# Pairing GpSimd's products by C in a selective-scan kernel, with the first B product and a dt product moved to the chunk's end

### What does this kernel compute?

```python
def step(h, inp):                       # selective scan over time, in both branches
    dt_t, B_t, C_t, u_t = inp
    dA = jnp.exp(dt_t[..., None] * A)
    h = dA * h + (dt_t * u_t)[..., None] * B_t[:, None, :]
    return (h, jnp.einsum('bdn,bn->bd', h, C_t))
...
y = ys.transpose(1, 0, 2) + u * D_skip  # u = silu(conv(x)), dt = softplus(...)
return y * jax.nn.silu(z) @ W_out.T
...
x = x + _L0_conv_ref(_gn(x), ...)       # low-rank convolution
x = x + _L1_conv_ref(_gn(x), ...)       # two scans (two channel orders), layer norms, projection
x = x + _L2_conv_ref(_gn(x), ...)       # depthwise 5x5
x = x + _L3_conv_ref(_gn(x), ...)       # four directional passes
```

### What does the change do?

GpSimd multiplies the states of two units by C in one instruction, at the even slots, and the semaphore s_hc counts pairs. The B product of unit 1 and the product dt u move to slot 7 of the chunk before. VectorE makes silu of z at slot 1 instead of slot 0, and ScalarE its last step after the next decay. The store of dt is issued at the end of the queue's loop instead of the head of its next turn.

```diff
--- before.py
+++ after.py
@@ -461,7 +461,7 @@
 C_ROWS = slice(3 * STATE_ROWS, 4 * STATE_ROWS)
 POOL_FIRST, POOL_EVERY, POOL_N = 1, 3, 3
 POOL_UNITS = tuple(POOL_FIRST + POOL_EVERY * i for i in range(POOL_N))
-POOL_AT = {0: (0, POOL_UNITS[0]), 2: (0, POOL_UNITS[1]), 4: (0, POOL_UNITS[2])}
+POOL_AT = {2: (0, POOL_UNITS[1]), 4: (0, POOL_UNITS[2]), 7: (1, POOL_UNITS[0])}
 SPREAD_AT = {0: ((0, 4), (0, 2)), 2: ((0, 7),), 6: ((1, 0),), 7: ((1, 1),)}
 SPREAD_ORDER = (0, 1, 4, 2, 3, 7, 5, 6)
 VECTOR_UNITS = tuple(u for u in range(UNITS_M) if u not in POOL_UNITS)
@@ -701,17 +701,23 @@
         at = DA_AT + dg * T1
         return pairs[gu % 2][:, at + 1:at + T1]
 
-    def times_c(eng, gu, signal):
+    def pairs_done(eng, gu):
+
+        ge(eng, s_hc, (gu + 1) // 2)
+
+    def times_c(eng, gu, n, signal):
+
         if gu < 0:
             return
-        g = gu // HALF_UNITS
-        eng.wait_ge(s_scan, gu + 1)
+        g, u, slot = gu // HALF_UNITS, gu % UNITS_M, gu % 4
+        eng.wait_ge(s_scan, gu + n)
         if gu % HALF_UNITS == 0 or signal is s_last:
             eng.wait_ge(s_cld[g % C_SLOTS], C_LOAD * (g // C_SLOTS + 1))
 
         ge(eng, s_sum, (gu - 4) // 2 + 1)
-        eng.tensor_tensor(HC[:, gu % 4, :, :], HS[:, gu % UNITS_M, :, 1:],
-                          CS[:, g % C_SLOTS, gu % HALF_UNITS, :].unsqueeze(1).to_broadcast([P, DG, T]), ALU.mult).then_inc(signal, 1)
+        rows = CS[:, g % C_SLOTS, gu % HALF_UNITS:gu % HALF_UNITS + n, :]
+        eng.tensor_tensor(HC[:, slot:slot + n, :, :], HS[:, u:u + n, :, 1:],
+                          rows.unsqueeze(2).to_broadcast([P, n, DG, T]), ALU.mult).then_inc(signal, 1)
 
     def sync(sp):
         def load_xs(k):
@@ -738,7 +744,7 @@
             g = 2 * k + half
             sp.wait_ge(s_cst, 16 * (k + 1))
 
-            ge(sp, s_hc, HALF_UNITS * (g - C_SLOTS + 1))
+            pairs_done(sp, HALF_UNITS * (g - C_SLOTS + 1))
             for n in range(NB):
                 at = n * UNITS_M + half * HALF_UNITS
                 rows = c_dram[k % 2, at:at + HALF_UNITS].rearrange("u t -> (u t)")
@@ -777,12 +783,12 @@
         spread(1)
         for j in range(J):
             if j > 0:
-                store_dd(j + 1)
                 spread(j + 1)
             store_c(j + 1)
             spread_c(j + 1, 0)
             spread_c(j + 1, 1)
             load_xs(j + 4)
+            store_dd(j + 2)
 
     def tensor(pe):
         def uz(k):
@@ -867,7 +873,7 @@
 
         def add_states(pair):
 
-            pe.wait_ge(s_hc, min(2 * pair + 2, GU - 1))
+            pairs_done(pe, 2 * pair + 2)
             if 2 * pair + 2 == GU:
                 pe.wait_ge(s_last, 1)
             for q in range(QUADS):
@@ -1095,9 +1101,10 @@
                     silu_log(j + 2, 1)
                     silu_sigmoid(j + 2, 0)
                     copy_b(gu + 4)
-                    silu_sigmoid(j + 2, 1)
                 put_in(gu + 1)
                 decay(gu + 1)
+                if u == 0:
+                    silu_sigmoid(j + 2, 1)
                 if u == 1:
                     dt_raw(j + 2)
                 if u == 2:
@@ -1123,16 +1130,16 @@
         out_copy(J - 1)
 
     def vector(v):
-        def silus(k):
+        def silu(k, n):
 
             if k >= J:
                 return
 
             ge(v, s_sum, NG * (k - U_SLOTS) + 1)
             ge(v, s_yg, k - Z_SLOTS + 1)
-            for n, (to, bias) in enumerate(((U[:, k % U_SLOTS, :], conv_bias[:, 0:1]), (SZ[:, k % Z_SLOTS, :], vcol[:, 1:2]))):
-                v.wait_ge(s_sg, 2 * k + n + 1)
-                nc.vector.scalar_tensor_tensor(to, UZ[n][:, 0:T], bias, SE[:, n, :], ALU.add, ALU.mult).then_inc(s_silu, 1)
+            v.wait_ge(s_sg, 2 * k + n + 1)
+            to, bias = ((U[:, k % U_SLOTS, :], conv_bias[:, 0:1]), (SZ[:, k % Z_SLOTS, :], vcol[:, 1:2]))[n]
+            nc.vector.scalar_tensor_tensor(to, UZ[n][:, 0:T], bias, SE[:, n, :], ALU.add, ALU.mult).then_inc(s_silu, 1)
 
         def silu_denominators(k):
 
@@ -1172,7 +1179,7 @@
             v.wait_ge(s_da, gu + 1)
             v.wait_ge(*((s_dbp, on_pool(gu) + 1) if u in POOL_UNITS else (s_db, on_vector(gu) + 1)))
 
-            ge(v, s_hc, gu - UNITS_M + 1)
+            pairs_done(v, gu - UNITS_M + 1)
 
             ge(v, s_keep, 2 * min(k, J - B) - (u < HALF_UNITS and k <= J - B))
             v.wait_ge(s_in, gu + 1)
@@ -1185,9 +1192,11 @@
                 at = DA_AT + dg * T1
                 nc.vector.memset(t[:, at:at + 1], 0.0).then_inc(s_da0, 1)
         silu_denominators(0)
-        silus(0)
+        silu(0, 0)
+        silu(0, 1)
         silu_denominators(1)
-        silus(1)
+        silu(1, 0)
+        silu(1, 1)
         silu_denominators(2)
         times_b(0)
         for j in range(J):
@@ -1198,12 +1207,12 @@
                     gate(j - 1)
                 scan(gu)
                 between.vector(v, j, u)
-                if u == 0:
-                    silus(j + 2)
+                if u < 2:
+                    silu(j + 2, u)
                 if u == 7:
                     silu_denominators(j + 3)
 
-        times_c(v, GU - 1, s_last)
+        times_c(v, GU - 1, 1, s_last)
         gate(J - 1)
 
     def gpsimd(pool):
@@ -1271,23 +1280,25 @@
         log_full(1)
         dt_sum(1)
         dtu(1)
+        times_b(POOL_FIRST)
         for j in range(J):
             for u in range(UNITS_M):
-                times_c(pool, j * UNITS_M + u - 1, s_hc)
+                if u % 2 == 0:
+                    times_c(pool, j * UNITS_M + u - 2, 2, s_hc)
                 if u == HALF_UNITS:
                     keep(j, 0)
-                if u == 1:
+                if u == 0:
                     keep(j - 1, 1)
                 if u == 5:
                     sp_rest(j + 2)
                 if u == 7:
                     log_full(j + 2)
                     dt_sum(j + 2)
+                    dtu(j + 2)
                 if u in POOL_AT:
                     ahead, unit = POOL_AT[u]
                     times_b((j + ahead) * UNITS_M + unit)
-                if u == 0 and j > 0:
-                    dtu(j + 1)
+        times_c(pool, GU - 2, 1, s_hc)
 
     def keep_warm(n, bank):
```

### Where does the old version spend its time?

The page is one execution under the profiler, slowest core; times in us unless marked ns, Lnnn a source line. Parts: engine busy times, 40 slices in busy tenths (PEclk is TensorE's granted clock), DMA queues, the critical chain, the costliest instruction groups (busy, mean ns, idle before and its releaser), DMA issues. The chain is left out here.

```text
span 1137.5 us, 19333 instructions; the slowest of 8 cores (1128.1 to 1137.5 us)
## 1 busy us (share of the span) xinstructions
PE 860.4 (76%) x6733; PEld 355.9 (31%) x6733; DVE 802.5 (71%) x914; ACT 772.6 (68%) x1766; POOL 733.0 (64%) x494
## 2 busy tenths in 40 slices
PE   0899657766668768777876787687667879999995
PEld 0444212211122112212211221222112347766773
DVE  4254159988998999999899989999988642222222
ACT  1156768878877887787788878877854268644276
POOL 4200049999999999999999999999997200000001
PEclk9989857868877788988887877888777989999998
DMA  6900178787788777888788777877772100000001
GB/s 144 187 1 1 35 173 173 171 177 161 174 178 175 175 168 165 174 178 173 156 174 183 174 166 173 174 172 168 169 162 51 24 1 2 3 3 2 3 2 58
DMA packets 45364, 136.60 MB, mean 120 GB/s; under 512 B 12792, under 2 KB 18802, under 8 KB 45010
## 3 DMA queue, kind: packets, MB, share of 16 engines
q1 hardware_dynamic: 45266, 135.36, 54.1%
HBM read 107.81 MB, written 16.11 MB: 109 GB/s over the span
## 5 line engine op out<-in xcount | busy, mean ns | idle before, releaser
L1181 DVE TENSOR_TENSOR_SCAN a_arena<-k_pair,a_arena 128x898 f32<-128x898 f32 x224 | 448.7, 2016 | 22.8 <-ACT k_pair L1058 16.7
L713 POOL TENSOR_TENSOR a_arena<-a_arena 128x896 f32<-128x896 f32 x223 | 428.5, 1934 | 15.9 <-PE k_bank L875 9.2
L1058 ACT ACTIVATE k_pair<-a_arena,a_a_neg 128x448 f32<-128x448 f32 x448 | 265.4, 626 | 11.8 <-DVE a_arena L1181 9.5
L861 PE MATMUL k_bank<-a_B,a_sel 96*128 96x448 bf16 x224 | 100.1, 447 | 165.0 <-ACT a_BS L1030 89.2
L1167 DVE TENSOR_TENSOR a_arena<-k_bank,a_arena 128x896 f32<-128x896 f32 x140 | 150.5, 1075 | 26.6 <-DMA a_arena<-dd_scratch 13.2
L1250 POOL TENSOR_TENSOR a_arena<-a_BS,a_arena 128x896 f32<-128x896 f32 x84 | 149.4, 1779 | 0.9 <-ACT a_BS L1030 0.9
L1806 POOL TENSOR_TENSOR d_OUT<-d_OUT,d_X3BC 128x896 f32<-128x896 f32 x3 | 6.3, 2085 | 220.9 <-ACT d_OUT L1940 220.9
L875 PE MATMUL k_bank<-a_arena,k_ksel 128*32 128x448 f32 x896 | 133.2, 677 | 10.4 <-POOL a_arena L713 8.7
L861 PEld LDWEIGHTS k_bank<-a_B,a_sel 96*128 96x128 bf16 x224 | 23.6, 105 | 302.1 <-ACT a_BS L1030 155.7
L247 PE MATMUL k_bank<-a_arena 96*128 96x448 f32 x168 | 70.8, 578 | 32.0 <-DMA a_arena<-a_arena 32.0
L1813 PE MATMUL k_bank<-d_warm 128*128 128x448 bf16 (+1 forms) x266 | 92.3, 376 | 0.0
(11 more groups left out here) (196 smaller groups left out, 1464.6 us busy)
## 6 DMA issues: line engine op xcount, KB each, us to landing
a_arena<-c_scratch SPq DMA_DIRECT2D x224, 224.0 KB, 6.0
a_arena<-dd_scratch SPq DMA_DIRECT2D x108, 448.0 KB, 8.2
dd_scratch<-a_arena SPq DMA_DIRECT2D x28, 448.0 KB, 3.2
a_arena<-a_XH SPq DMA_DIRECT2D x112, 56.0 KB, 6.9
a_arena<-a_arena SPq DMA_DIRECT2D x12, 232.0 KB, 11.7
a_arena<-a_arena SPq DMA_DIRECT2D x12, 174.0 KB, 15.0
a_arena<-dd_scratch SPq DMA_DIRECT2D x8, 224.0 KB, 6.3
a_arena<-cw_scratch SPq DMA_DIRECT2D x4, 392.0 KB, 6.9
```

The costliest lines, as they stand in the source:

```text
L713: eng.tensor_tensor(HC[:, gu % 4, :, :], HS[:, gu % UNITS_M, :, 1:], CS[:, g % C_SLOTS, gu % HALF_UNITS, :].unsqueeze(1).to_broadcast([P, ...
L861: nc.tensor.matmul(BK[:, 0:T], sel[:, u, :], B3[:, k % 2, :], start=True, stop=True).then_inc(s_bsp, 1)
L1058: ins = nc.scalar.activation(decays(gu, dg), DDB[:, k % 2, br * DG + dg, 0, :], ACT.Exp, scale=a_neg[:, a:a + 1])
L1181: nc.vector.tensor_tensor_scan(h, pairs[gu % 2][:, DA_AT:DA_AT + DG * T1], b, 0.0, ALU.mult, ALU.add).then_inc(s_scan, 1)
```

### How fast was the old version?

| | |
|---|---|
| time, median of 3 runs | 1138.11 us (1135.04 to 1139.5) |
| the profiled execution: time, span of its slowest core | 1139.33 us, 1137.5 us |
| spans of the eight cores | 1128.1 to 1137.5 us |
| busy: PE, DVE, ACT, POOL | 860.4, 802.5, 772.6, 733.0 us |
| busy shares: PE, DVE, ACT, POOL | 76%, 71%, 68%, 64% |

### Did it help?

Run time went up by 8.8%.

The changed kernel took 1238.59 us (median of 4 runs, 1236.38 to 1252.45) against 1138.23 us: a ratio of 1.0876, 95% interval 1.0858 to 1.0895, slower by 100 us. In the run of 1252.45 us the cores of one die ran at a lower clock, and the ratio leaves it out.

A forecast was written before the change was run, and what follows sets the result against it. GpSimd and VectorE were taken as nearly full, with a ring through TensorE, VectorE and GpSimd (3.9 + 5.5 + 18.5 = 27.9 us, or 27.2) exceeding the 25.6 us chunk; 1.8 us more in 27 chunks, 49 us, gives 1187 us, range 1145 to 1206.

The forecast's parts named there:

- merging calls saves 1.3 us of GpSimd's time a chunk: GpSimd's products by C: a pair takes about 3.5 us instead of 3.87; four calls fewer save 1.3 of 25.6 us.
- the ring closes: TensorE's sum to spread, VectorE's product and scans, GpSimd's pairs wait in a circle: 27.9 us against 25.6; slower 0.80.
- The other side that it had allowed for: TensorE's part hides behind VectorE's work, no ring closes, GpSimd's 1.3 us in 28 chunks comes off: 1102 us; faster 0.15.
- The length of the ring: TensorE 3.9, VectorE 5.5 and GpSimd 18.5 us make 27.9 us a chunk; forecast 1.8 us more in each of 27 chunks.
- a discount of 0.5 us: TensorE's part of the ring: its sums vary, and if it is shorter the ring is 27.2 us instead of 27.9.
- the 0.4 us taken off for overlapping starts: GpSimd's part of the ring: its operations sum to 18.9 us, some 0.4 less because starts overlap, so 18.5.

### Why the direction was right and the size half of it

**Main cause.** The change closed a ring through three engines. The scans go in chunks, turns of a loop with eight units of work, one at each slot; TensorE spreads B, that is, a matmul copies a row of B over the partitions. GpSimd's products of units 6 and 7 by C came later, because a pair is one instruction of 3.67 us and because dt u (1.14 us) and the next chunk's first B product (1.77 us) had been put ahead of the last pair. TensorE, which runs in program order, sums the states of units 6 and 7 ahead of the spread of B that VectorE needs at slot 2; VectorE's scans then hold up GpSimd's next pairs. With the sum alone moved behind that spread the kernel took 1152.93 us instead of 1238.59, so this link carries 86 of the 100 us lost. With ScalarE's logarithm also issued earlier it took 1135.25 us, ratio 0.9961 (0.9932 to 0.9991) to the kernel before.

**That merging calls saves 1.3 us of GpSimd's time a chunk: too much, and beside the point.** The forecast drew a line through 448 and 896 elements (1.14 and 1.93 us) and got 3.53 us for a pair. A pair took 3.67, so a chunk's four pairs save 0.8 us against eight products of 1.934 us. The line had also been drawn through two kinds of operation, those of dt (448) and the product by C (896), and the product by B, of 896 elements as well, takes 1.77 us. GpSimd's busy time did fall, from 733.0 to 718.0 us, and the ring more than took it back as idle time: 68 us of waiting for scans in 500 us of trace, where there had been 0.8. The Trainium skill, "GPSIMD Engine Reference", section "Performance versus the Vector engine", gives 4497 ns for a `tensor_tensor` addition of 2048 float32 elements; scaled to 1792 elements that is an estimate of 3.93 us. The 3.67 us here lie between it and the forecast's 3.53.

**That the ring closes: right.** The forecast said that TensorE's sum of units 6 and 7, the dt projection and the spread, then VectorE's product and scans, then GpSimd's pairs form a ring longer than a chunk. The trace after shows these stations in this order: sum, dt projection and spread on TensorE 3.9 us (3.92 in the turn measured), VectorE's product, gate and two scans 5.5 (5.55), then GpSimd. The other side that it had allowed for, that TensorE's part would hide behind VectorE's work and the time fall to 1102 us, did not come: VectorE waited 83 us in 500 us for the spread, against 9.5 before.

**The length of the ring: this step failed.** The forecast added the ring up to 27.9 us a chunk, against a chunk of 25.6 before, then counted only 1.8 us of loss in each of 27 chunks, a discount of 0.5 us in case TensorE's part was shorter, and so 49 us in all. Measured were 100. Two things were missing.
- The ring without the long wait is 28.7 us: the pairs are longer (3 x 0.14 = 0.4 us), and the 0.4 us taken off for overlapping starts were too much, as the trace shows 0.1 (the three dt operations start 1.21 to 1.22 us apart, though each takes 1.14). TensorE's part was not shorter, so the discount of 0.5 us was wrong too. With the chunk of 25.6 us as the base, the loss in 27 chunks should have been 3.1 us each, not 1.8: 35 us more.
- In nine chunks of 31 us GpSimd stood for 2.2 to 2.7 us ahead of the first of its three dt operations, until ScalarE's logarithm was there (0.8 us in nine chunks before the change). The forecast put this wait at nothing. GpSimd now comes to that place behind the products of units 4 and 5, no longer behind that of unit 6 as well, while ScalarE took the logarithm behind the exponentials of silu, whose input comes from TensorE. With the logarithm issued ahead of them, at the head of its slot, the kernel took 1221.02 us: 17.6 us less.

The two are 53 us, and the forecast missed by 52.

**Which part of the change costs what.** The pairs alone, with both moves undone, took 1179.05 us (41 us lost), the moves alone 1202.85 us (65 us lost). In the first it was mostly another link that closed: VectorE's scan of unit 1 waited 40.8 us in 500 us for GpSimd's B product, now behind a pair, and its wait for the spread (8.6 us) was no longer than before the change. So the loss of a part could not be read off the ring of the whole change: 19 us had been expected for the pairs alone.

**How it could have been read ahead.** The Trainium skill, "Perfetto Trace Analysis", section "Identifying the Most-Contended Engine", says to optimise the engine of the highest occupancy first. In the scans GpSimd was that engine (435.7 of the 450 us from 300 to 750, 97%), and its busy time did fall; the time still rose, since after the change GpSimd was no longer bound by its own work but waited in the ring (370.2 us busy in the same stretch). What decided was where in GpSimd's order the result stood that another engine waits for.

### What carries over to other kernels?

When two engines are both nearly full and feed each other, write down the ring from one result to its own next turn, through every engine that runs in program order, and compare its length with the time of a turn; an instruction that is moved into the ring lengthens it, and a merged pair holds up what stands behind it, even where busy time is saved. Here the moves alone cost 65 us and the merging alone 41. Count at every station also the operand that comes from outside the ring, as it is the one that is late when the order changes. An instruction that the ring needs soon, such as a spread or a projection that depends on nothing late, belongs ahead of one that waits for the ring.

### What did the runs show of the hardware?

GpSimd's operation on two operands takes 1.14 us for 448 elements a partition (dt), 1.93 for 896 and 3.67 for 1792 (the products by C), in float32: the second doubling costs more per element (1.94 ns) than the first (1.77 ns), so a fixed part of 0.34 us read off the two small sizes was not what a merged call saved (0.20 us). The sizes also belong to different operands: the product by B takes 1.77 us for 896 elements. No run here parts the size from the operands.

TensorE's part of the ring runs at the lower clock, and did so before the change. The sum of eight matmuls took 1.72 us at 570.12 us, after an idle time of 2.79 us, and 0.96 us when it stood between other work at 583.41; the windows (start:end, us, PE busy us, granted clock, DMA share, GB/s) show a clock of 0.50 for the first, 1.2 GHz, and 1.00, 2.4 GHz, for the second:

```profile
570.10:573.90 3.80, 3.78 (x11) 0.50 1.02 221
583.40:584.40 1.00, 1.00 (x11) 1.00 1.11 265
```

The clock had fallen by 566.77 us already, where one matmul of the spread took 0.56 us instead of 0.36 after an idle time of 3.84 us, a wait for ScalarE. In the kernel before the clock was 0.50 as well from 522.50 to 526.95 us, after an idle time of 3.43 us, and the same sum took 1.72 us with no wait ahead of it. So the ring did not bring the lower clock. How much shorter the ring would be at the full clock was not tried.
